# Attention and FFN in one software pipeline: 15 leading steps in place of 16, the output of attention three steps behind, the low half of P split and transposed ahead of that of h

## The edit

- The attention side runs 15 steps ahead of the FFN instead of 16, and 22 early steps are spread over the setup instead of 23.
- The product of P and V, its division by the row sums and the write to `ao` come three steps behind a unit's transposition, not four.
- All later stages of a tile (the split of `ao`, its transposition, the output projection, x1, second layernorm, rounding and transposition of x) go one lag forward, so that they keep their distance to the FFN.
- On GpSimd the low half of P is computed ahead of that of h, and SyncE issues the transposition of P ahead of that of h.
- The two rope products on GpSimd come at `tile_live(-3)` instead of -4, and their sum on VectorE at -2 instead of -3, moved from the end of the step to ahead of the low half of V.

Hunks that only take one off a lag are left out of the diff below.

```diff
@@ -41,8 +41,8 @@
 X_SCALE = 2.0 ** 11
 
 HD = 32
-LEAD = 16
-EARLY = 23
+LEAD = 15
+EARLY = 22
 LAST = 8
 GROUP = 8
...
@@ -484,12 +484,20 @@
                     ge(sp, x1_out[m], dma_count(b, c - 3))
                     sp.dma_start(x1f[m], x1_rows[bass.ds(at, P), :]).then_inc(x1f_in[m], 16)
 
-                if tile_live(8):
-                    ge(sp, aol_ready, b + kc - 8 + 4)
+                if tile_live(7):
+                    ge(sp, aol_ready, b + kc - 7 + 4)
                     sp.sem_inc(sp_waited, 1)
-                    ge(sp, w_ready, b + kc - 8)
+                    ge(sp, w_ready, b + kc - 7)
                     sp.sem_inc(sp_waited, 1)
                     sp.dma_start_transpose(aot, aop.rearrange("p w n -> p (w n)")).then_inc(aot_in, 16)
+
+                if live or 0 <= b + kc - 2 < STEPS:
+                    ge(sp, pl_ready, b + kc - 1)
+                    sp.sem_inc(sp_waited, 1)
+                    ge(sp, o_ready, b + kc - 3)
+                    sp.sem_inc(sp_waited, 1)
+                    sp.dma_start_transpose(pt[kc % 2], pp.rearrange("p w n -> p (w n)")
+                                           ).then_inc(pt_in[kc % 2], 16)
 
                 if ffn_live(b, c - 1):
                     ge(sp, hlo_ready, b + c)
@@ -499,21 +507,13 @@
                     sp.dma_start_transpose(hpart[(c - 1) % 2], hdp.rearrange("p w n -> p (w n)")
                                            ).then_inc(hpart_in[(c - 1) % 2], 16)
 
-                if live or 0 <= b + kc - 2 < STEPS:
-                    ge(sp, pl_ready, b + kc - 1)
+                if tile_live(13):
+                    ge(sp, xql_ready, b + kc - 13 + 4)
                     sp.sem_inc(sp_waited, 1)
-                    ge(sp, o_ready, b + kc - 3)
+                    ge(sp, u_ready, b + kc - 13 - 4)
                     sp.sem_inc(sp_waited, 1)
-                    sp.dma_start_transpose(pt[kc % 2], pp.rearrange("p w n -> p (w n)")
-                                           ).then_inc(pt_in[kc % 2], 16)
-
-                if tile_live(14):
-                    ge(sp, xql_ready, b + kc - 14 + 4)
-                    sp.sem_inc(sp_waited, 1)
-                    ge(sp, u_ready, b + kc - 14 - 4)
-                    sp.sem_inc(sp_waited, 1)
-                    sp.dma_start_transpose(xq[((kc - 14) // 4) % 2], xp.rearrange("p w n -> p (w n)")
-                                           ).then_inc(xq_in[((kc - 14) // 4) % 2], 16)
+                    sp.dma_start_transpose(xq[((kc - 13) // 4) % 2], xp.rearrange("p w n -> p (w n)")
+                                           ).then_inc(xq_in[((kc - 13) // 4) % 2], 16)
 
             row_major = "(n p) k -> p n k"
             rows_of = "p (n k) -> p n k"
...
@@ -598,13 +598,13 @@
                                      up_t[:, 1, k, cols], k == 0, k == KT - 1)
                     last.then_inc(u_ready, 1)
 
-                if unit(4):
-                    if (kc - 4) % 4 == 0:
-                        ge(pe, v_ready, b + kc - 4 + 4)
-                    ge(pe, pt_in[(kc - 4) % 2], turned(b, kc - 4))
-                    ge(pe, ao_ready, b + kc - 4)
-                    u, tile = (kc - 4) % 4, pt[(kc - 4) % 2]
-                    vh, vl = vpart[((kc - 4) // 4) % 2]
+                if unit(3):
+                    if (kc - 3) % 4 == 0:
+                        ge(pe, v_ready, b + kc - 3 + 4)
+                    ge(pe, pt_in[(kc - 3) % 2], turned(b, kc - 3))
+                    ge(pe, ao_ready, b + kc - 3)
+                    u, tile = (kc - 3) % 4, pt[(kc - 3) % 2]
+                    vh, vl = vpart[((kc - 3) // 4) % 2]
                     for n in range(NR):
                         last = three(o_ps[:, n, 0:KD], tile[:, n, :], tile[:, NR + n, :],
                                      vh[:, u, :], vl[:, u, :], True, True)
...
@@ -736,8 +736,8 @@
                     ge(act, hpart_in[c % 2], turned(b, c - 2) if not isinstance(b, int) or b + c >= 2 else 0)
                     nc.scalar.activation(hdp[:, 0, :], hd, ACT.Copy).then_inc(hhi_ready, 1)
 
-                if tile_live(14):
-                    ge(act, xd_ready, b + kc - 14 + 4)
+                if tile_live(13):
+                    ge(act, xd_ready, b + kc - 13 + 4)
                     nc.scalar.activation(xp[:, 0, :], xn2, ACT.Copy, scale=X_SCALE).then_inc(xqh_ready, 4)
 
                 if tile_live(-4):
...
@@ -843,14 +843,14 @@
                     nc.gpsimd.tensor_tensor(blocks(hd), blocks(yq[(c - 1) % 2]), spread(hm[(c - 1) % 2], NB), ALU.mult
                                             ).then_inc(hd_ready, 1)
 
-                if ffn_live(b, c - 1):
-                    ge(pool, hhi_ready, b + c)
-                    nc.gpsimd.tensor_tensor(hdp[:, 1, :], hd, hdp[:, 0, :], ALU.subtract).then_inc(hlo_ready, 1)
-
                 if unit(2):
                     ge(pool, ph_ready, b + kc - 1)
                     nc.gpsimd.tensor_tensor(pp[:, 1, :], sm[kc % 2].rearrange("p h t -> p (h t)"), pp[:, 0, :],
                                             ALU.subtract).then_inc(pl_ready, 1)
+
+                if ffn_live(b, c - 1):
+                    ge(pool, hhi_ready, b + c)
+                    nc.gpsimd.tensor_tensor(hdp[:, 1, :], hd, hdp[:, 0, :], ALU.subtract).then_inc(hlo_ready, 1)
 
                 if ffn_live(b, c):
                     ge(pool, hinv_ready, b + c + 1)
@@ -863,14 +863,14 @@
                     ge(pool, xn_ready, b + kc + 5)
                     nc.gpsimd.tensor_tensor(rstd, arg, half_neg[:], ALU.pow).then_inc(rstd_ready, 4)
 
-                if tile_live(-4):
-                    ge(pool, xn_ready, b + kc + 4 + 4)
-                    ge(pool, qr_ready, b + kc + 4)
+                if tile_live(-3):
+                    ge(pool, xn_ready, b + kc + 3 + 4)
+                    ge(pool, qr_ready, b + kc + 3)
                     nc.gpsimd.tensor_tensor(halves(qs), rot(xn), halves(rope_s[:]), ALU.mult).then_inc(qs_ready, 4)
 
-                if tile_live(-4):
-                    ge(pool, xn_ready, b + kc + 4 + 4)
-                    ge(pool, qlo_ready, b + kc + 4)
+                if tile_live(-3):
+                    ge(pool, xn_ready, b + kc + 3 + 4)
+                    ge(pool, qlo_ready, b + kc + 3)
                     nc.gpsimd.tensor_tensor(qc, xn, rope_c[:], ALU.mult).then_inc(qc_ready, 4)
 
                 if tile_live(-2):
...
@@ -998,17 +998,22 @@
                     ge(v, z_ready, b + c)
                     v.scalar_tensor_tensor(y, bk_ht[:], SNAP_FLOOR, y, ALU.max, ALU.subtract).then_inc(q_ready, 1)
 
+                if tile_live(-2):
+                    ge(v, qc_ready, b + kc + 2 + 4)
+                    ge(v, qs_ready, b + kc + 2 + 4)
+                    v.tensor_tensor(qc, qc, qs, ALU.add).then_inc(qr_ready, 4)
+
                 if tile_live(1):
                     par = ((kc - 1) // 4) % 2
                     ge(v, vhi_ready, b + kc - 1 + 4)
...
@@ -1025,17 +1030,17 @@
                     ge(v, h_ready, b + c + 1)
                     v.tensor_reduce(hmax_ps, blocks(hh32), AX, ALU.max, apply_absolute_value=True).then_inc(hst, 1)
 
-                if unit(4):
-                    ge(v, o_ready, b + kc - 3)
-                    ge(v, ao_ready, b + kc - 4)
+                if unit(3):
+                    ge(v, o_ready, b + kc - 2)
+                    ge(v, ao_ready, b + kc - 3)
                     v.reciprocal(rsum.unsqueeze(2), o_ps[:, :, HD:KD]).then_inc(rsum_ready, 1)
 
-                if unit(4):
-                    u = (kc - 4) % 4
-                    ge(v, rsum_ready, b + kc - 3)
+                if unit(3):
+                    u = (kc - 3) % 4
+                    ge(v, rsum_ready, b + kc - 2)
                     if u == 0:
-                        ge(v, aol_ready, b + kc - 4 - 4)
-                    v.tensor_tensor(ao[((kc - 4) // 4) % 2][:, u * P:(u + 1) * P].rearrange("p (h d) -> p h d", d=HD),
+                        ge(v, aol_ready, b + kc - 3 - 4)
+                    v.tensor_tensor(ao[((kc - 3) // 4) % 2][:, u * P:(u + 1) * P].rearrange("p (h d) -> p h d", d=HD),
                                     o_ps[:, :, 0:HD], rsum.unsqueeze(2).broadcast_to([P, NR, HD]), ALU.mult
                                     ).then_inc(ao_ready, 1)
 
```

More of the change, by code:

```diff
@@ L467, in step @@
                     sp.dma_start(xr[par], x_rows[bass.ds(at, P), :]).then_inc(xr_in[par], 16)
[L469 to L472, removed]
+                if tile_live(9):
+                    par = ((kc - 9) // 4) % 2
+                    at = sp.snap(tile_rows(b, kc, 9)) if live else tile_rows(b, kc, 9)
+                    ge(sp, x1_ready, b + kc - 9 + 4)
                     sp.dma_start(x1_rows[bass.ds(at, P), :], x1[par]).then_inc(x1_out[par], 16)
@@ L620, in step @@
                     last.then_inc(s_ready, 1)
[L622 to L625, removed]
+                if tile_live(8):
+                    ge(pe, aot_in, 4 * b + 4 * (kc - 8) + 16)
+                    ge(pe, xst, upto(b + kc - 8))
```

(73 more changed lines are left out.)

## The program it belongs to

```python
    x = x + _L0_xattn_ref(_layernorm(x, axis=-1), ctx_512, ctx_512, L0_xattn_q_norm_w, L0_xattn_k_norm_w, L0_xattn_w_out)
    x = x + _L0_ffn_ref(_layernorm(x, axis=-1), L0_ffn_gate_w, L0_ffn_up_w, L0_ffn_down_w)
...
        q = _rms_norm(q, q_norm_w)
        k = _rms_norm(k, k_norm_w)
...
        q = q * cos + _rotate_half(q) * sin
        k = k * cos + _rotate_half(k) * sin
        qg = q.reshape(B, N_KV_HEADS, g, T, hd)
        scores = jnp.einsum('bgnqd,bgkd->bgnqk', qg, k) * scale
        scores = jnp.where(causal, scores, jnp.asarray(-1e+30, scores.dtype))
        attn = jax.nn.softmax(scores, axis=-1)
        out = jnp.einsum('bgnqk,bgkd->bgnqd', attn, v)
...
        return out @ w_out.T
...
            max_abs = jnp.max(jnp.abs(blocks), axis=-1)
            scales = jnp.maximum(max_abs / _FP8_MAX, _EPS)
            q = (blocks / scales[..., None]).astype(jnp.float8_e4m3fn).astype(jnp.float32)
            return (q * scales[..., None]).reshape(rows, feat)

        def _mx_linear(x2d, w):
            return _mx_dequant(x2d) @ _mx_dequant(w).T
...
        gate = _mx_linear(x2d, gate_w)
        up = _mx_linear(x2d, up_w)
        h = jax.nn.silu(gate) * up
        out = _mx_linear(h, down_w)
```

## Where the time went without the edit

| what | value |
|---|---|
| time, median of 3 executions | 1357.17 us (1357.1 to 1358.72) |
| the profiled execution's own time | 1357.95 us |
| its span | 1356.2 us |
| TensorE matmuls busy | 1225.8 us (90%) |
| VectorE busy | 1111.4 us (82%) |
| GpSimd busy | 1038.9 us (77%) |
| ScalarE busy | 757.2 us (56%) |
| chain that ended last: PE, DVE, POOL, issue, ACT, DMA | 67%, 11%, 9%, 7%, 3%, 2% |

### Its profile

The page is one execution under the profiler, slowest core; times in us unless marked ns, Lnnn a source line. Parts: engine busy times, 40 slices in busy tenths (PEclk is TensorE's granted clock), DMA queues, the critical chain, the costliest instruction groups (busy, mean ns, idle before and its releaser), DMA issues.

```text
span 1356.2 us, 26045 instructions
## 1 busy us (share of the span) xinstructions
PE 1225.8 (90%) x7296; PEld 602.6 (44%) x7296; DVE 1111.4 (82%) x2203; ACT 757.2 (56%) x1585; POOL 1038.9 (77%) x966
## 2 busy tenths in 40 slices
PE   0454549999999999999999999999999999999997
PEld 0233324444444444444444444444444444444442
DVE  7999778888888888888888888888888888876553
ACT  1667774565665666555555555556556556543221
POOL 3878996887888888887888888888888878765552
PEclk9975769999999999999999999999999999999998
DMA  9845744667666566655566566655666666663222
GB/s 315 308 112 131 170 94 90 122 129 139 132 134 129 128 127 128 134 128 129 130 136 129 127 124 134 129 127 129 137 133 133 130 116 133 128 127 79 62 55 55
DMA packets 467286, 177.40 MB, mean 131 GB/s; under 512 B 431904, under 2 KB 436384, under 8 KB 466208
## 3 DMA queue, kind: packets, MB, share of 16 engines
q1 hardware_dynamic: 467232, 176.77, 58.9%
HBM read 55.05 MB, written 16.78 MB: 53 GB/s over the span
## 4 chain that ended last, share of the span: by engine, by line
PE 67%; DVE 11%; POOL 9%; issue 7%; ACT 3%; DMA 2%; POOLq 0%; DVEq 0%; ACTq 0%; SPq 0%
PE bk_acc L646 6%; PE bk_gate L646 6%; PE bk_up L648 6%; PE bk_up L646 6%; PE bk_gate L647 6%; PE bk_up L647 6%; PE bk_gate L648 6%; PE bk_acc L648 6%; PE bk_acc L647 6%; DVE area L1138 2%; PE bk_row L646 2%; PE bk_row L647 2%; PE bk_row L648 2%; PE bk_s L618 2%; POOL area L843 2%
## 5 line engine op out<-in xcount | busy, mean ns | idle before, releaser
L708 ACT ACTIVATE bk_ht<-area 128x512 f32<-128x512 f32 x128 | 77.0, 602 | 291.6 <-POOL area L858 291.6
L848 POOL TENSOR_TENSOR area<-area 128x512 f16<-128x512 f32 x128 | 148.1, 1157 | 100.1 <-ACT area L737 100.1
L843 POOL TENSOR_TENSOR area<-area 128x512 f32<-128x512 f32 x128 | 135.6, 1059 | 110.4 <-DVE area L999 110.3
L646 PE MATMUL bk_acc<-down_t,area 128*128 128x512 f16 x512 | 195.0, 381 | 6.7 <-DMA area<-area 6.7
L646 PE MATMUL bk_gate<-gate_t,area 128*128 128x512 f16 x512 | 194.6, 380 | 1.6 <-DMA area<-area 0.9
L647 PE MATMUL bk_acc<-down_t,area 128*128 128x512 f16 x512 | 194.8, 380 | 0.0
L648 PE MATMUL bk_acc<-down_t,area 128*128 128x512 f16 x512 | 194.8, 380 | 0.0
L647 PE MATMUL bk_gate<-gate_t,area 128*128 128x512 f16 x512 | 194.6, 380 | 0.0
L648 PE MATMUL bk_gate<-gate_t,area 128*128 128x512 f16 x512 | 194.5, 380 | 0.0
L646 PE MATMUL bk_up<-up_t,area 128*128 128x512 f16 x512 | 194.0, 379 | 0.0
L647 PE MATMUL bk_up<-up_t,area 128*128 128x512 f16 x512 | 194.0, 379 | 0.0
(11 more groups left out here) (187 smaller groups left out, 2759.1 us busy)
## 6 DMA issues: line engine op xcount, KB each, us to landing
area<-in_x_dram SPq DMA_DIRECT2D x64, 256.0 KB, 3.0
area<-area SPq DMA_TRANSPOSE x576, 3.1
x_scratch<-area SPq DMA_DIRECT2D x32, 256.0 KB, 2.2
area<-x_scratch SPq DMA_DIRECT2D x32, 256.0 KB, 3.0
out_dram<-area SPq DMA_DIRECT2D x32, 256.0 KB, 2.2
gate_t<-in_L_ffn_gate_w_dram SPq DMA_DIRECT2D x4, 1024.0 KB, 9.5
up_t<-in_L_ffn_up_w_dram SPq DMA_DIRECT2D x1, 4096.0 KB, 19.2
down_t<-in_L_ffn_down_w_dram SPq DMA_DIRECT2D x1, 4096.0 KB, 21.1
```

Source lines behind the costliest of these rows:

```text
L646: pe.matmul(dst, lhs_hi, rhs_hi, start=start, stop=False)
L843: nc.gpsimd.tensor_tensor(blocks(hd), blocks(yq[(c - 1) % 2]), spread(hm[(c - 1) % 2], NB), ALU.mult).then_inc(hd_ready, 1)
L848: nc.gpsimd.tensor_tensor(hdp[:, 1, :], hd, hdp[:, 0, :], ALU.subtract).then_inc(hlo_ready, 1)
```

## Measured

New time over old: 1.0097, so slower.

| | before | after |
|---|---|---|
| time, median | 1356.80 us (7 executions, 1355.15 to 1358.72) | 1371.17 us (7 executions, 1360.83 to 1373.86) |
| the profiled execution, its span | 1357.95, 1356.2 us | 1369.72, 1367.9 us |
| first gate product of the FFN starts at | 205.9 us | 213.8 us |
| from it to the first matmul of the last gate product | 1125.0 us | 1129.4 us |
| TensorE matmuls busy | 1225.8 us | 1226.7 us |

The change made the kernel slower: the ratio over all the executions is 1.0097 (95% interval 1.0081 to 1.0112), that of the two medians 1.0106. Between the two profiled executions the span grew by 11.7 us: 7.9 us in the setup, 4.5 us over the FFN steps, and 0.6 us less behind the last gate product.

What follows compares the result with a forecast made beforehand. TensorE was taken to bound the loop, the chain through P's split and transposition the setup. Saving 4.5 us there and adding 0.4 us of score matmuls gave about -4 us: 1353.3 us, range 1348.5 to 1359.5.

Steps and rivals of the forecast that it cites:

- the later stages keep their place against the FFN, so their work moves nowhere: Rest of the later stages: their distance to the FFN stays the same, so none of their work moves; no time counted.
- The term of the setup: Setup chain: one unit's split of P (1.12 us) and the transposition behind it (3.37 us) leave the path, 4.5 us saved.
- The check on P's lag: Loop: P's split starts near 506.6, not 508.4, leaving about 1.8 us of slack, expected to be enough in most steps.
- P landing late: Loop, one step of four: TensorE waits 0.3 us in each of 32 tiles, 10 us, giving 1363 us; slower by over 0.2%: 0.20.
- the loop could only lose: Loop: TensorE is busy 300.00 of 300 us, so reordering other engines gains nothing and can only make it wait.

## Review

### Why the prediction was wrong

The forecast was 1353.3 us, faster; the kernel took 1371.17 us.

**The main cause.** The loss comes from the 15 leading steps and the placement of the stages that goes with them. With 16 leading steps and that placement kept, and only the product of P and V three steps behind and P ahead of h, the kernel took 1356.47 us, and the kernel before, run beside it, 1356.78.

A lead of 15 steps with unchanged lags at the head of a tile moves the statistics of a coming tile one FFN step, and the rope part with its new lags two, against the maximum over the blocks of x and the rest of the later stages, and VectorE gets two heavy steps in a row. Its work per tile hardly grew (30.8 to 31.1 us), but the step before the critical one went from 6.57 to 9.36 us. In most tiles VectorE then works 19.8 us without a pause up to its product with the gate, which frees the PSUM bank that TensorE's next gate product writes. The slack between the two fell from 0.92 to 0.06 us, and TensorE lost 0.38 us in four tiles of five. With the rope sum in that step cut from 640 to 32 columns, the waits went, the FFN steps took 7.2 us less and the time fell from 1371.17 to 1363.11 us. So the loop's part of the loss is shown by a run. The larger part lies in the setup (7.9 of the 11.7 us between the two profiled executions; the FFN steps are 4.5, as fewer stray waits hide some of the loss), and there the steps of the loss are read from the trace.

**The step that failed first: "the later stages keep their place against the FFN, so their work moves nowhere".** It is true of those stages, and it overlooks the others. The stages at the head of a tile (its loads, statistics and first normalisation, the low half of V) kept their lag to the transposition of a unit, which itself went one step nearer to the FFN, and the rope was placed anew. The sum of the prediction has no term for them. So they moved against the later ones, and the prediction never laid out who meets whom in the four steps of a tile. A mean of 259 of 300 us busy on VectorE looked like 14% of room. By steps it was 10.3 us of work in a step of 8.3, with 0.66 us of slack behind it.

**The term of the setup: 4.5 us less were expected, 7.9 us more were measured.** One unit did leave the setup, but its split and transposition did not leave the chain: the last of each is still there. At the end of the setup, that chain ran 3.7 us later at the split of P, which took 0.5 us and its transposition 1.1 us longer, and 2.6 us of statistics stood between the maximum and the last roundings of the weights, where none had stood; together 7.9 us. The last is the same meeting on VectorE as in the loop, and it came back when only the statistics of the kernel before were put one step later: the FFN started 3.8 us later, with the split of P 2.1 us late and 1.9 us of statistics behind the maximum. But in the changed kernel the statistics put one step forward left that place and the FFN started no sooner (215.0 us against 213.8), so their length is not what moving them would give back. A loss seen early in the setup, 4.3 us at 62 us, where VectorE and through it the roundings wait for the late rope products, is not what the end depends on: with the rope part put back, that slice of the weights came 3.5 us sooner and the FFN still started at 213.9 us. Why the split of P itself starts 3.7 us late is only read from the trace: GpSimd ends its work on x 1.9 us later and then rounds one more slice of the weights (2.1 us) ahead of the split. No run isolates that.

**The check on P's lag was right in the loop.** The transposed P was expected to land with 1.8 us to spare, and the loop of the changed kernel shows no wait for it: between 400 and 1200 us it lands 2.9 us ahead of its product in the median and 0.12 us at the least. With the product with V three steps behind and P ahead of h in an otherwise unchanged kernel the time was the same (ratio 0.9999, 0.9990 to 1.0009). Only in the setup, which the check left out, did TensorE wait for P in that kernel, 2.8 us at the longest, and the FFN started 1.6 us later. The way in which the prediction saw the time come out slower, P landing late, was thus not the one by which it did.

**That the loop could only lose was nearly right.** TensorE was busy 300.00 of 300 us between 400 and 700 us, and the change cost the FFN steps 4.5 us. There was a little to gain all the same, since over most of the loop stray waits had cost 3.4 us before.

**Still open.** In the changed kernel the statistics alone one step forward gave 1388.2 us, and the rope part alone put back gave 1405.9 us, so neither is the one stage to blame. The work of the two steps does not tell it all either: in the kernel before with the statistics one step later it stayed at 16.9 us, and yet TensorE waited for the same product in 20 tiles and the kernel took 1380.99 us, with GpSimd standing still for the statistics. About half of the 2.5 us by which the work of the two steps grew with the change is not new work but the same operations taking longer beside GpSimd's (last section), and no run isolates its share of the loss. An arrangement of all stages for a lead of 15 was not tried. One of seven executions of the changed kernel took 1360.8 us where the others took 1369.7 to 1373.9; what it did otherwise is not known, and it is as fast as the kernel with the rope sum cut (1360.6 to 1364.8).

### What to carry to other kernels

In a software pipeline with stages done once in several steps, a change of the lead is a change of phase: write down for each engine which periodic stages share a step, before and after, and compare each step's work with that step's length, not the mean. The slack to watch is the time from an engine's last access to a shared bank to TensorE's next write of it; here a mean load of 86% left only 0.66 us in a step of 8.3 us. Try the parts of such a change alone: here one part was free, and the rest cost all.

### What the runs showed of the hardware

A VectorE operation with two inputs in SBUF ran longer in this kernel when a GpSimd operation ran beside it. In the kernel after, the low half of x starts at the moment at which GpSimd starts the first rope product:

```profile
851.67 2.11 DVE L1068 SCALAR_TENSOR_TENSOR area<-area 128x512 f16<-128x512 f32 x1
```

and in GpSimd's timeline:

```profile
851.67 1.56 POOL L869 TENSOR_TENSOR area<-area,rope_s 128x640 f32<-128x640 f32 x1
853.18 2.00 POOL L874 TENSOR_TENSOR area<-area,rope_c 128x640 f32<-128x640 f32 x1
```

Its median in the loop is 2.10 us, its minimum 0.69 us; before the change, when the rope products fell into another step, the median was 1.16 us. The rope sum went from 0.77 us (1.77 at most) to 0.82 us. The last operation of the statistics (L1105) works on one column and took 0.93 us at 863.18, beside

```profile
863.04 1.05 POOL L899 TENSOR_TENSOR area<-area 128x512 f32<-128x512 f32 x1
```

Its median went from 0.41 us before the change to 0.86; with the statistics one step later in the kernel before, or one step forward in the changed one, it took 0.16 us each time. The Trainium skill states such a rule (page "SBUF — State Buffer", section "Who interferes with whom"): a VectorE instruction with two SBUF inputs contends with a GpSimd instruction that reads SBUF, and the one that comes second waits. By that rule the lengths here are waits and not slower work, and the trace agrees as far as it goes: 2.11 us are 0.69 us and most of the 1.56 us of GpSimd's product. So the phase of GpSimd's products against VectorE added some 0.9 us at the median to a step that was already the heaviest and 0.45 us to the one behind it, about half of the 2.5 us by which the work of the two grew. The stall is 0.38 us, so the longer operations alone could account for it, but no run isolates its share of the loss.
